# Local feed-forward split into two halves and woven into the attention tiles, in a chain of four transformer parts

**Profiler page.** How to read it: one execution, slowest core, us unless ns; L and a number is a source line. 1 busy time by engine, 2 the same in 40 slices (tenths; PEclk the granted TensorE clock), 3 DMA queues, 4 the chain that set the end, 5 groups by cost and what they waited for, 6 DMA issues and landing times.

```text
span 643.8 us, 10253 instructions
## 1 busy us (share of the span) xinstructions
PE 490.7 (76%) x4272; PEld 365.6 (57%) x4273; DVE 436.1 (68%) x826; ACT 224.2 (35%) x369; POOL 64.6 (10%) x34
## 2 busy tenths in 40 slices
PE   4389999999443778898767788766696787886757
PEld 2188999898212356677734555555253555655524
DVE  6989877952778889785257877662338667774243
ACT  2224333220431233335134433532344334542222
POOL 3300000000000400000011211110102111111020
PEclk9789999995755777789667988969596788986569
DMA  8100000010000000000000000000000000000000
GB/s 360 58 2 3 3 4 3 3 35 1 1 0 0 1 1 1 0 2 1 2 0 0 1 1 0 2 1 0 0 1 0 1 0 2 1 1 1 0 0 34
DMA packets 1485, 8.43 MB, mean 13 GB/s; under 512 B 160, under 2 KB 160, under 8 KB 1184
## 3 DMA queue, kind: packets, MB, share of 16 engines
q1 hardware_dynamic: 1440, 7.78, 3.1%
HBM read 7.26 MB, written 0.52 MB: 12 GB/s over the span
## 4 chain that ended last, share of the span: by engine, by line
PE 48%; DVE 34%; ACT 12%; issue 5%; DMA 1%; ACTq 0%; DVEq 0%
PE ps L231 11%; PE ps L483 7%; PE ps L328 5%; PE ps L577 4%; DVE blk L673 4%; PE ps L448 4%; PE ps L496 3%; PE ps L542 2%; DVE blk L915 2%; ACT PT L1158 2%; PE ps L435 2%; ACT blk L1123 2%; ACT blk L1120 2%; PE ps L584 2%; DVE stats L608 2%
## 5 line engine op out<-in xcount | busy, mean ns | idle before, releaser
L483 PE MATMUL ps<-w_f,full 128*128 128x512 f32 x96 | 61.4, 789 | 17.1 <-DVE blk L963 11.2
L1226 POOL TENSOR_TENSOR blk<-blk 128x1024 f32<-128x1024 f32 x16 | 37.5, 2343 | 213.5 <-DVE blk L921 213.5
L905 DVE TENSOR_REDUCE ss<-blk 128x16 f32<-128x1024 f32 x16 | 19.5, 1219 | 50.4 <-ACT blk L1120 50.4
L231 PE MATMUL ps<-blk,stA 128*128 128x64 bf16 (+1 forms) x576 | 49.7, 227 | 4.1 <-issue 4.1
L483 PEld LDWEIGHTS ps<-w_f,full 128*128 128x128 f32 x96 | 23.6, 264 | 45.4 <-issue 44.9
L1148 ACT ACTIVATE blk<-ps 128x512 f32<-128x512 f32 x16 | 9.6, 597 | 104.9 <-PE ps L496 104.9
L1046 ACT ACTIVATE St<-ps 128x512 f32<-128x512 f32 x32 | 19.1, 598 | 73.9 <-PE ps L231 73.9
L231 PEld LDWEIGHTS ps<-blk,stA 128*128 128x128 bf16 x576 | 34.8, 104 | 14.5 <-issue 8.4
L231 PE MATMUL ps<-blk,stB 128*128 128x64 bf16 (+1 forms) x288 | 39.7, 228 | 0.0
L328 PE MATMUL ps<-V,PT 128*64 128x9 f32 x512 | 37.8, 213 | 0.0
L542 PE MATMUL ps<-blk,PT 128*128 128x65 f32 x256 | 35.0, 295 | 3.5 <-ACT PT L1165 3.5
(11 more groups left out here) (196 smaller groups left out, 1089.6 us busy)
## 6 DMA issues: line engine op xcount, KB each, us to landing
w_f<-f_dram SPq DMA_DIRECT2D x2, 1689.0 KB, 13.6
w_x<-l_dram SPq DMA_DIRECT2D x1, 774.0 KB, 6.5
w_f<-ffn_dram SPq DMA_DIRECT2D x1, 561.0 KB, 8.2
w_f<-l_dram SPq DMA_DIRECT2D x1, 514.0 KB, 3.6
X<-x_dram SPq DMA_DIRECT2D x1, 512.0 KB, 3.6
ctxT<-ctxT_dram SPq DMA_DIRECT2D x1, 512.0 KB, 4.8
OT<-maskT_dram SPq DMA_DIRECT2D x1, 512.0 KB, 7.3
out_dram<-Z SPq DMA_DIRECT2D x1, 512.0 KB, 2.6
```

What stands on the lines that cost most here:

```text
L231: return mm(out, l, r, start=start, stop=False, skip_group_check=True)
L483: i = mm(ps[:, c, :], hT[:, n, :], W[:, F_QKV + 512 * c:F_QKV + 512 * (c + 1)], start=True, stop=True)
L905: step(v.tensor_reduce(ss[:, :], SQ.rearrange("p (h j) -> p h j", j=LD), AX.X, ALU.add))
L1226: g_.tensor_tensor(R[:, n % 2, :], R[:, n % 2, :], T2, ALU.add).then_inc(sem("rot_sum"), 1)
```

**Timings so far.**

- time, median of 3 runs (lowest, highest): 645.08 us (642.61, 645.52)
- the profiled execution, its own time: 645.61 us
- the profiled execution, span: 643.8 us
- busy: TensorE products, weight loads: 490.7 us (76%), 365.6 us (57%)
- busy: VectorE: 436.1 us (68%)
- busy: ScalarE: 224.2 us (35%)
- busy: GpSimd: 64.6 us (10%)
- TensorE's granted clock, mean of the span: 0.814
- local part: its first and last instructions: from 322.9 us to the end

**Computes.**

```python
def reference(x, ctx, ...):
    x = x + cross_attention_with_relative_positions(ctx, ctx, layernorm(x), masks)
    x = x + fake_quantised_feed_forward(layernorm(x))
    x = x + cross_attention(layernorm(x), ctx, ctx)
    x = x + local(layernorm(x))
    return x

def local(x):
    for l in range(2):
        x = layer(x, *weights[l])
    return x

def layer(x, wqkv, qs, ks, wo, lg, lb, w1, b1, w2, b2):  # x [8, 128, 128]
    h = shift_token(x)              # channels 64..127 come from the token before
    q, k, v = split(h @ wqkv, 3)    # 8 heads of 64 each
    q = l2norm(q) * qs
    k = l2norm(k) * ks
    q, k = rotary_xpos(q, k)
    # keys j with i - 64 <= j <= i, scores times 8
    o = softmax(mask(8 * q @ k.T)) @ v
    x = x + o @ wo
    h = shift_token(x)
    h = (h - mean(h)) / sqrt(var(h) + 1e-5) * lg + lb
    a, g = split(h @ w1 + b1, 2)    # 341 columns each
    x = x + (a * gelu(g)) @ w2 + b2
    return x
```

**Change tried.** In the tiles: q and k are no longer copied to `UQ`; VectorE reads them in PSUM, and the next q, k, v product waits for `rotated`. The values are weighed into banks 5 and 6 instead of 0 and 1. VectorE adds the two rotary parts (GpSimd did). VectorE takes the largest score, negated, in bfloat16; TensorE adds it to the scores in PSUM with two bfloat16 products (`shift`), and the exponential reads PSUM; the subtraction on VectorE is gone. The order within VectorE's and ScalarE's streams is new: a tile's output is divided, and its heads normalised, one round later.

In the feed-forward: sequences 0 to 3 and 4 to 7 are halves of their own. The first half's shift, norm and first units stand inside tiles 5 to 7; its last unit, its product down and the second half stand after the tiles, and in layer 0 beside the next layer's turned input and its first q, k and v. ScalarE loads the table of Gelu once for each half, and after the first half of each layer the tables of logarithm and exponential again. The output is stored in two halves.

```diff
             def qkv(l, n):
-                    if n >= 3:
-                        pe.wait_ge(sem("lo_norm"), b + n - 2)
+                    pe.wait_ge(sem("rotated"), b + n)
             def turn_qk(l, n):
-                        pe.wait_ge(sem("p_turned"), 2 * (b + n - 1))
+                    pe.wait_ge(sem("lo_norm"), b + n - 1)
             def score(l, n):
-                        pe.wait_ge(sem("lless_max"), b + n)
+                    pe.wait_ge(sem("lexp"), b + n)
+            def shift(l, n):
+                pe.wait_ge(sem("lmax"), NB * l + n + 1)
+                for c in range(2):
+                    i = add(ps[:, 3 + c, :], ident_b[:, :],
+                            lneg[:, n % 2, 4 * c:4 * c + 4].rearrange("p (h o) -> p h o", o=1).to_broadcast([P, 4, P]))
+                i.then_inc(sem("lshifted"), 1)
             def weigh(l, n):
-                        i = mm(ps[:, h // 4, 65 * (h % 4):65 * (h % 4 + 1)], P1[:, n % 2, P * h:P * (h + 1)],
+                    i = mm(ps[:, 5 + h // 4, 65 * (h % 4):65 * (h % 4 + 1)], P1[:, n % 2, P * h:P * (h + 1)],
...
+            for l in range(2):
+                for n in range(NB):
+                    shift(l, n)
+                    if n == 7:
+                        hidden(l, 0)
+                    if n + 2 < NB:
+                        qkv(l, n + 2)
+                    if n + 1 < NB:
+                        turn_qk(l, n + 1)
+                    if n >= 1:
+                        turn_o(l, n - 1)
+                    turn_p(l, n)
+                    if n >= 1:
+                        project_o(l, n - 1)
+                    if n + 1 < NB:
+                        score(l, n + 1)
+                    if n == 6:
+                        turn_norm(l, 0)
+                    if n == 7:
+                        hidden(l, 1)
+                    weigh(l, n)
+                    if n == 5:
+                        shift_tokens(l, 0)
+                hidden(l, 2)
+                turn_o(l, NB - 1)
+                project_o(l, NB - 1)
+                down(l, 0)
+                shift_tokens(l, 1)
+                if l == 0:
+                    turn_z(1, 0)
+                    qkv(1, 0)
+                turn_norm(l, 1)
+                hidden(l, 3)
+                hidden(l, 4)
+                if l == 0:
+                    qkv(1, 1)
+                hidden(l, 5)
+                down(l, 1)
+                if l == 0:
+                    turn_qk(1, 0)
+                    turn_z(1, 1)
+                    score(1, 0)
...
         def _(dve):
+            def rotate(l, n):
+                b = NB * l
+                dve.wait_ge(sem("squared"), b + n + 1)
+                u = ps[:, 0:2, :].rearrange("p s (h j) -> p s h j", h=LH)
...
+                settle()
+                dve.wait_ge(sem("rotated"), b + n + 1)
+                step(v.tensor_tensor(R[:, n % 2, :], R[:, n % 2, :], T2, ALU.add))
+                step(v.tensor_reduce(ss[:, :], SQ.rearrange("p (h j) -> p h j", j=LD), AX.X, ALU.add))
...
+            def largest(l, n):
...
+                v.tensor_reduce(lneg[:, n % 2, :], ps[:, 3:5, :].rearrange("p b (h k) -> p (b h) k", k=P),
+                                AX.X, ALU.max, negate=True).then_inc(sem("lmax"), 1)
...
+                for n in range(NB):
+                    largest(l, n)
+                    if n >= 1:
+                        divide_output(l, n - 1)
+                    if 2 <= n + 1 < NB:
+                        unit_norm(l, n + 1)
+                    if n + 2 < NB:
+                        rotate(l, n + 2)
+                    if n == 6:
+                        norm_half(l, 0)
+                    if n == 7:
+                        gate(l, 0)
+                    if n >= 1:
+                        add_output(l, n - 1)
+                gate(l, 1)
+                divide_output(l, NB - 1)
+                gate(l, 2)
+                add_output(l, NB - 1)
+                add_down(l, 0)
+                norm_half(l, 1)
+                if l == 0:
+                    rotate(1, 0)
+                gate(l, 3)
+                gate(l, 4)
+                gate(l, 5)
...
         def _(act):
-                    step(a(UQ[:, n % 2, :], qk, ACT.Copy))
...
+                for n in range(NB):
+                    if n == 6:
+                        take_halves(l, 0)
+                    exponential(l, n)
+                    if n + 2 < NB:
+                        square(l, n + 2)
+                    if n == 7:
+                        nc.scalar.preload_act_table(ACT.Gelu)
+                        take_gelu(l, 0)
+                    if n + 1 < NB:
+                        take_turned_qk(l, n + 1)
...
         def _(pool):
-                for n in range(NB):
-                    pool.wait_ge(sem("rotated"), NB * l + n + 1)
-                    g_.tensor_tensor(R[:, n % 2, :], R[:, n % 2, :], T2, ALU.add).then_inc(sem("rot_sum"), 1)
```

More of the change, by code:

```diff
@@ L161, in build @@
         m1 = sb("m1", [2, HG])
+        lneg = sb("lneg", [2, LH], BF16)
         tabs = sb("tabs", [2, 2, 2, LD])
@@ new lines, in turn_z, with qkv @@
+            def turn_z(l, h):
+                for n in range(4 * h, 4 * h + 4):
+                    pe.wait_ge(sem("z"), n + 1 if l == 0 else 2 * NB + h + 1)
+                    i = tr(ps[:, 6 + h, (n % 4) * P:(n % 4 + 1) * P], Z[:, n, :], ident)
+                i.then_inc(sem("zT_ps"), 1)
+            def qkv(l, n):
+                W, b = w_f[:, l, :], NB * l
+                pe.wait_ge(sem("zT"), 2 * l + n // 4 + 1)
+                if n >= 1:
+                    pe.wait_ge(sem("qkv_read"), b + n)
+                    pe.wait_ge(sem("rotated"), b + n)
+                for c in range(3):
+                    i = mm(ps[:, c, :], hT[:, n, :], W[:, F_QKV + 512 * c:F_QKV + 512 * (c + 1)], start=True, stop=True)
+                i.then_inc(sem("qkv_ps"), 1)
@@ new lines, in turn_qk @@
+            def turn_qk(l, n):
+                b = NB * l
+                pe.wait_ge(sem("rope"), b + n + 1)
+                if n == 0:
+                    pe.wait_ge(sem("zT"), 2 + l)
+                elif n >= 2:
+                    pe.wait_ge(sem("lo_norm"), b + n - 1)
+                else:
+                    pe.wait_ge(sem("kT"), b + n)
+                for c in range(2):
+                    for j in range(4):
+                        i = tr(ps[:, 5 + c, P * j:P * (j + 1)], R[:, n % 2, P * (4 * c + j):P * (4 * c + j + 1)], ident)
+                i.then_inc(sem("qkT_ps"), 1)
@@ new lines, in score @@
+            def score(l, n):
+                b = NB * l
+                pe.wait_ge(sem("kT"), b + n + 1)
+                if n >= 1:
+                    pe.wait_ge(sem("lexp"), b + n)
+                for c in range(2):
+                    add(ps[:, 3 + c, :], ident_b[:, :],
+                        band_b[:, :].rearrange("p (o k) -> p o k", o=1).to_broadcast([P, 4, P]), start=True)
+                for h in range(LH):
+                    d, j = 64 * (h % 2), h // 2
+                    i = add(ps[:, 3 + h % 2, P * j:P * (j + 1)], QT[d:d + 64, n % 2, j, :], KT[d:d + 64, n % 2, j, :])
+                i.then_inc(sem("lscores"), 1)
@@ new lines, in shift, with turn_o @@
+            def shift(l, n):
+                pe.wait_ge(sem("lmax"), NB * l + n + 1)
+                for c in range(2):
+                    i = add(ps[:, 3 + c, :], ident_b[:, :],
+                            lneg[:, n % 2, 4 * c:4 * c + 4].rearrange("p (h o) -> p h o", o=1).to_broadcast([P, 4, P]))
+                i.then_inc(sem("lshifted"), 1)
+            def turn_o(l, n):
+                pe.wait_ge(sem("lo_norm"), NB * l + n + 1)
+                if n >= 1:
+                    pe.wait_ge(sem("z"), NB + 10 * l + n)
+                else:
+                    pe.wait_ge(sem("zT"), 2 * l + 2)
+                for j in range(4):
+                    i = tr(ps[:, 7, P * j:P * (j + 1)], LO[:, n % 2, P * j:P * (j + 1)], ident)
+                i.then_inc(sem("loT_ps"), 1)
@@ new lines, in project_o, with turn_p @@
+            def project_o(l, n):
+                pe.wait_ge(sem("loT"), NB * l + n + 1)
+                for j in range(4):
+                    i = mm(ps[:, 7, 0:P], LOT[:, j, :], w_f[:, l, F_WO + P * j:F_WO + P * (j + 1)], start=(j == 0), stop=(j == 3))
+                i.then_inc(sem("lwo_ps"), 1)
+            def turn_p(l, n):
+                b = NB * l
+                pe.wait_ge(sem("lexp"), b + n + 1)
+                if n + 1 < NB:
+                    pe.wait_ge(sem("kT"), b + n + 2)
+                for c in range(2):
+                    for j in range(4):
+                        i = tr(ps[:, 5 + c, P * j:P * (j + 1)], S1[:, n % 2, P * (4 * c + j):P * (4 * c + j + 1)], ident)
+                    i.then_inc(sem("pT_ps"), 1)
@@ new lines, in weigh @@
+            def weigh(l, n):
+                b = NB * l
+                pe.wait_ge(sem("qkv_read"), b + n + 1)
+                for h in range(LH):
+                    if h % 4 == 0:
```

(154 more changed lines are left out.)

362 lines of the change are left out of this document (94 added, 268 removed).

**Estimate beforehand.** The prediction took a loop of waits, with no engine full, to bound the middle tiles. Savings of 28 (tiles) + 8 + 7 (feed-forwards) + 3 (starts) - 2 (loads, stalls) = 44 us gave 601 us, range 583 to 622.

**Effect.** Faster: a run takes 7.0% less time than it did.

The changed kernel takes 598.72 us (median of 4 runs, 596.07 to 603.55) against 645.14 us: ratio 0.9297, 95% interval 0.9232 to 0.9361. It is 46.4 us faster. Two runs of the experiments, 611.68 and 662.19 us, were over 1.5% longer than the fastest run of their kernel, in a slower state, and medians, ranges and ratios are given without them.

What follows compares the result with a forecast made beforehand.

Steps and rivals of the forecast that it cites:

- A loop of waits sets the round: Middle tiles: no engine is full; a loop from one q, k, v product to the next sets the 13.80 us.
- The wait for the division: Middle tiles: the q, k, v product waits 1.11 us for the division, and this wait goes.
- The exchange of work: Tiles: GpSimd's 2.34 us become a VectorE pass, VectorE loses the subtraction, TensorE gains two products, some 0.5 us.
- The clock: Middle tiles: TensorE's 11.18 us at clock 0.87 become about 9.7 at full clock, 10.2 with the shift.
- the sum of the tiles: Tiles: some 12 steady rounds of 11.4 us save 28 us, and the layer starts 3 us.
- the starts: Start of each layer: loses the copy and half of GpSimd's pass, 3 us in all.
- The feed-forward's term: Feed-forwards: only TensorE's pauses and the slow clock behind them go, 8 us in layer 0, 7 in layer 1.
- table loads and stalls: Tiles 6 and 7: more table loads and in-order stalls cost 2 us.
- The way to a slower kernel: Tiles: VectorE's longer stream keeps rounds at 13.8 us, stalls outweigh overlap, 652 us; chance of over 0.5% slower 0.04.

**Why the prediction was right, and where its steps missed.**

The forecast was 601 us (583 to 622); the kernel took 598.72. The main cause is that the attention tiles were pipelined anew: with the new tiles and the old feed-forward the kernel took 614.2 us, so by the medians 31.4 of the 46.4 us are theirs. The piece on which the new tiles depend most is the order of ScalarE's stream: with only that order put back (turned copies ahead of the exponential and of the squares of q and k) the changed kernel took 653.3 us, more than the 645 us of the kernel before. Whether the new order alone, put into the kernel before, would have shortened it was not tried.

**"A loop of waits sets the round" held, but its largest piece was not named.** The forecast counted the wait for the divided output, the extra copy of q and k (1.05 us) and GpSimd's addition (2.34 us). In the kernel before, the product of one tile ended at 531.37 us and the squares of its result began only at 534.79. In these 3.4 us ScalarE waited 0.9 us for the turned q and k and then served other tiles. ScalarE was busy for only 6.12 of 13.80 us, and that share hid it: an engine that works one instruction after another can hold up a loop though it is half idle. With the old order put back into the changed kernel, the steady rounds of layer 0 went from 10.75 to 14.0 us.

**The wait for the division was real and small.** With the values weighed into the old banks again, and so the wait back, the rounds went from 10.75 to 11.52 us, with 0.54 us of wait for the division in each, and the kernel took 604.8 us. The intervals of the two kernels overlap, but the traces from the first q, k, v product on differ by 7.4 us (278.7 and 271.4), about what ten such rounds give.

**The exchange of work was hardly a source of the gain.** The forecast took GpSimd's 2.34 us to be cut out of the loop, but the chain that ended last holds no GpSimd instruction in the middle round read from the kernel before. With the rotary sum back on GpSimd and the subtraction of the largest score back on VectorE the kernel took 600.6 us, the same within the intervals: its rounds are 0.27 us longer, and the first layer's start is 2.5 us shorter. The stretching of small operations beside GpSimd is real: in the kernel before, VectorE operations of 128x16 elements that take 0.17 us elsewhere took 1.42 us in eleven of the 16 tiles and 2.33 us in four others. The Trainium skill, "Perfetto Trace Analysis", section "Optimizing Scalar/DVE Operations", says that GpSimd and VectorE share an SBUF read port, so that moving work between them might not help. The trace agrees, in the stretching from 0.17 to 1.42 us and in the total of 600.6 against 598.7 us.

**The clock was rightly counted as a part only.** The forecast put the 11.18 us of TensorE time in a round at a clock of 0.87 down to 9.7 at full clock, 10.2 with the shift. The changed round shows 9.88 busy at 1.00, and it lasts 10.75 us where 11.4 were forecast. With useless products in the pause the old round fell from 13.8 to 12.6 us, its q, k, v product from 4.3 to 2.85, and the kernel took 636.2 us. The Trainium skill, "TensorE: Matmul & The Clock Gate", section "What's actually happening", calls the slow 1.2 GHz state the default and says that activity releases it; the filled pause agrees with that, with the product at 2.85 us.

**That the sum of the tiles came out was luck: two errors cancelled.** Forecast were 28 us from 12 middle rounds and 3 us from the starts. From the third to the eighth product of each layer the ten rounds gave 26.4 us (11.4 and 15.0) in the changed kernel, and 24.2 us with the new tiles alone. The starts did not shrink: from the first to the third product layer 0 went from 19.3 to 26.0 us, and layer 1, with the new tiles alone, from 17.9 to 24.9. In layer 0 TensorE waits 5.87 us ahead of the first scores, where it waited 1.18, and the third product now stands behind the first tile's shift, 2.2 us more. That is a term of the wrong sign. It was paid for by a term that was not in the sum: the draining of the last tiles, 43.2 us before and 31.1 us with the new tiles in layer 1, 39.3 and about 31.5 us in layer 0.

**The feed-forward's term had nearly the right size and the wrong place.** Forecast were 8 us in layer 0 and 7 in layer 1, 13 net of the 2 us for table loads and stalls. Measured are 15.5 us, from 614.2 to 598.7. The traces put 14.7 us where layer 0 passes to layer 1 (86.9 to 72.2 us), 2.2 us in the rounds behind it, and 0.1 us behind the eighth product of layer 1 (64.8 to 64.7). There the woven half lengthens the last tiles by 8.45 us (31.07 to 39.52) and shortens what follows by 8.50 (33.70 to 25.20). At the end nothing stands beside the second half: its norm runs alone, and its three units take 8.04 us for 12 instructions at a granted clock of 0.67. That is 0.67 us each, where the q, k, v product in the tiles takes 0.46 at 1.00. With the first half behind the tiles instead the kernel took 618.9 us, no better than undivided (614.2; the intervals overlap): the halves paid only where something of another tile or layer filled their waits.

**The way to a slower kernel did not happen in the changed kernel, but it is real.** The forecast's rival was that VectorE's longer stream, on whose rotation the product now waits, keeps the rounds at 13.8 us. In layer 0 only the second product waits for a rotation, 3.66 us; from the third on the product follows the shift without a pause. With ScalarE's old order put back the shift waits 1.93 us a round for VectorE, whose rotation starts late, and the rounds are 14.0 us and more. So what kept the rival away is an order that the forecast did not look at.

**What to carry to other kernels.**

Follow one tile around its loop and ask at each step what the engine did between the arrival of its input and its start; time spent on other tiles there is time of the loop, however idle that engine is on average. Put first in each stream what lies on the loop, and move work between engines only after that. Splitting a stage into halves pays where another tile's or layer's work stands beside each half; at the very end of a kernel it only doubles the short serial pieces.

**What the runs showed of the hardware.**

One loop can run at either speed of TensorE. With ScalarE's old order in the changed kernel, three rounds of layer 0 took 14.0 us at a granted clock of 1.00 and three rounds of layer 1 took 16.7 to 17.0 us at 0.80 or 0.81. The instructions were the same, and so were TensorE's two pauses, 1.93 and 2.15 us a round. In the kernel before, two rounds took 12.6 us at 1.00 and six took 13.7 to 14.0 us at 0.87 to 0.89, all with a pause of 1.1 us ahead of the product. So a single pair of rounds with different clocks can mislead; why the same loop ran at either speed stays open.

Five useless products, 1.24 us of TensorE, made the old kernel 9 us faster (645.6 to 636.2 us), as they took the place of a pause of 1.1 us ahead of the longest product of each round. With them seven of the ten rounds ran at a granted clock of 1.00, in 12.2 to 12.6 us, where two did without them.

In the kernel before, a VectorE operation of 128x16 elements, 0.17 us elsewhere, took 1.42 us in eleven of 16 tiles and 2.33 us in four, beside a GpSimd addition of 128x1024 elements (2.34 us).
